# Splitting the operands of the state update into fp32r halves, with streamed C-B products and unrolled turns, in a Mamba-2 layer

**Profiler page.** How to read it: one execution, slowest core, us unless ns; L and a number is a source line. 1 busy time by engine, 2 the same in 40 slices (tenths; PEclk the granted TensorE clock), 3 DMA queues, 4 the chain that set the end, 5 groups by cost and what they waited for, 6 DMA issues and landing times. The chain is left out here.

```text
span 2615.7 us, 61034 instructions
## 1 busy us (share of the span) xinstructions
PE 2376.2 (91%) x20923; PEld 1879.6 (72%) x20924; DVE 2127.3 (81%) x4187; ACT 1743.3 (67%) x3178; POOL 1623.4 (62%) x1442
## 2 busy tenths in 40 slices
PE   3627479999999999999999999999999999999997
PEld 3525467777777777777777777777777777777775
DVE  7785378887888878888889888888888788888886
ACT  1414367776777767777777777677777777777775
POOL 3127546666666666666666666667676666666664
PEclk9958789999999999999999999999999999999999
DMA  5828650000000000000012111100000000000002
GB/s 179 310 70 222 162 113 19 16 19 17 20 12 16 13 24 11 24 12 24 11 32 82 51 39 52 51 12 24 12 24 11 25 12 24 12 16 20 16 19 66
DMA packets 97763, 123.94 MB, mean 47 GB/s; under 512 B 13392, under 2 KB 73834, under 8 KB 97002
## 3 DMA queue, kind: packets, MB, share of 16 engines
q1 hardware_dynamic: 81414, 97.78, 11.7%
q0 software_dynamic: 10256, 13.11, 3.1%
q10 hardware_dynamic: 5780, 9.02, 1.2%
HBM read 83.56 MB, written 44.71 MB: 49 GB/s over the span
## 5 line engine op out<-in xcount | busy, mean ns | idle before, releaser
L1327 POOL TENSOR_TENSOR xdec<-xdt,gr 128x512 f32<-128x512 f32 x257 | 268.2, 1044 | 755.9 <-DVE xdt L1550 722.1
L1543 DVE SCALAR_TENSOR_TENSOR conv<-psX,gr,conv 128x256 f32<-128x256 f32 x1548 | 659.7, 477 | 40.4 <-ACT conv L1409 38.9
L1425 ACT ACTIVATE psSeg<-psSeg 128x512 f32<-128x512 f32 x516 | 300.4, 582 | 422.1 <-PE psSeg L1749 419.5
L1778 PEld LDWEIGHTS psYd<-xdt,dec 128*64 128x64 f32 x8192 | 262.0, 138 | 186.8 <-issue 186.8
L1564 DVE TENSOR_TENSOR dec<-psSeg,CBT_e 128x512 f32<-128x512 f32 x516 | 352.1, 682 | 16.6 <-ACT psSeg L1425 15.8
L1344 POOL TENSOR_TENSOR y<-y,zs 128x512 f32<-128x512 f32 x256 | 331.3, 1294 | 20.1
L1341 POOL TENSOR_TENSOR y<-y,xt 128x512 f32<-128x512 f32 x256 | 330.5, 1291 | 0.0
L1610 DVE TENSOR_TENSOR acc<-acc,psSO 128x256 f32<-128x256 f32 x241 | 101.1, 420 | 254.8 <-PE psSO L1813 254.8
L1778 PE MATMUL psYd<-xdt,dec 128*64 128x64 f32 x8192 | 297.9, 226 | 1.5 <-issue 1.5
L1409 ACT ACTIVATE conv<-psX,gr 128x256 f32<-128x256 f32 x516 | 276.6, 564 | 3.9 <-issue 1.8
L1331 POOL TENSOR_TENSOR xt<-xt,gr 128x512 f32<-128x512 f32 x257 | 268.3, 1044 | 0.0
(11 more groups left out here) (265 smaller groups left out, 5488.8 us busy)
## 6 DMA issues: line engine op xcount, KB each, us to landing
wexp<-in_w_expert SPq DMA_DIRECT2D x32, 384.0 KB, 4.4
wst<-in_L_attn_W_in ACTq DMA_DIRECT2D x16, 512.0 KB, 3.6
wst<-in_L_attn_W_out SPq DMA_DIRECT2D x16, 512.0 KB, 3.9
wst<-in_L_attn_W_in SPq DMA_DIRECT2D x16, 512.0 KB, 3.7
gr<-grp_dram SPq DMA_DIRECT2D x17, 272.0 KB, 2.8
grp_dram<-grp SPq DMA_DIRECT2D x1, 4352.0 KB, 14.4
odd_dram<-zrow SPq DMA_DIRECT2D x1, 4224.0 KB, 26.9
segL<-acs_dram SPq DMA_DIRECT2D x260, 12.0 KB
```

The lines of the kernel that those rows point to most:

```text
L1327: nc.gpsimd.tensor_tensor(xdec[n % 2][:, :, :], xdt[n % 2][:, :, :], per_head(n, 2), ALU.mult).then_inc(xdec_ok, 1)
L1425: nc.scalar.activation(psSeg[:, :, :], psSeg[:, :, :], ACT.Exp).then_inc(exp_ok, 1)
L1543: nc.vector.scalar_tensor_tensor(cacc[q % 2][:, j, :], x_bank(G, q, j)[:, k:k + SEG], const(q, j, k), cacc[q % 2][:, j, :], ALU.mult, ALU. ...
L1778: mm = nc.tensor.matmul(psYd[t0:t0 + P // 2, h, :], dec[(n // SG) % 2][:, n % SG, h, t0:t0 + P // 2], xdt[n % 2][:, h, :], start=True, sto ...
```

**Timings so far.**

| | us |
|---|---|
| median of three runs | 2616.74 (2616.59 to 2617.74) |
| profiled execution, its own time | 2617.49 |
| span in its profile | 2615.7 |

**Reference program.**

```python
xn = layernorm(x)                       # x: (2, 2048, 256) f32
out = x + attn(xn) + ffn(xn)            # ffn: a routed mixture of 32 experts

# attn: 64 heads of 64, state size 128
z, xBC, dt = split(xn @ W_in, ...)
xBC = silu(causal_conv4(xBC) + conv_b)
x, Bt, Ct = split(xBC, ...)
dt = clip(softplus(dt + dt_bias), 0, 100);  A = -exp(A_log)
xdt  = x * dt
A_cs = cumsum(dt * A) within a chunk
Y_diag = einsum(C, B, exp(segsum) lower, xdt)
states = einsum('bcln,bhcl,bclhp->bchpn', Bc, exp(A_cs[-1] - A_cs), xdt)   # the product that is changed
states_in = states carried over the chunks with their decay
Y_off  = einsum(C, states_in, exp(A_cs))
y = (Y_diag + Y_off + x * D) * silu(z)
attn = rmsnorm(y) * norm_weight @ W_out
```

**Patch.** B is fetched two chunks at a time into a small stage and split: ScalarE copies its high half to fp32r, VectorE subtracts that for the low half. The decayed x goes through an f32 tile: GpSimd multiplies, ScalarE copies the high half, GpSimd subtracts for the low half. The state update becomes three fp32r products, high by high, high by low, low by high, added up in PSUM. The C-B products lie in a ring of four pairs of chunks, and each pair is fetched anew in every half turn. The ring that stages x and the final rows shrinks from four tiles to two, the first turn takes over the split of half of sequence 0's x, and all eight turns are straight code.

```diff
-        Btok, CBT = sb("Btok_e", [P, NC, NS]), sb("CBT_e", [P, NC, P])
+        Btok, CBT = sb("Btok_e", [P, 2, NC, NS], F32R), sb("CBT_e", [P, NC // 2, P])
-        ring = [sb(f"ring{i}", [P, 2 * HID]) for i in range(4)]
+        ring = [sb(f"ring{i}", [P, 2 * HID]) for i in range(2)]
-        xdt, xdec = two("xdt", [P, GH, HD]), two("xdec", [P, GH, HD])
+        xdt = two("xdt", [P, GH, HD])
+        xd, xdf = hi_lo("xd", [P, GH, HD]), sb("xdf", [P, GH, HD])
+        bst = two("bst", [P, 2, NS])
...
     def turns(eng, step):
 
-        with eng.Fori(0, TURN_B - 1) as G:
-            for n in range(STEPS):
-                step(G, n, 0)
-        for G in (TURN_B - 1, TURN_B):
+        for G in range(TURNS):
             for n in range(STEPS):
                 step(G, n, G // TURN_B)
-        with eng.Fori(TURN_B + 1, TURNS - 1) as G:
-            for n in range(STEPS):
-                step(G, n, 1)
-        for n in range(STEPS):
-            step(TURNS - 1, n, 1)
...
+            def load_b(b, j):
+
+                if b or j >= 2:
+                    sp.wait_ge(bl_ok, UNITS * b + j - 1)
+                sp.dma_start(bst[j % 2][:, :, :], v["btok_dram"][b][:, 2 * j:2 * j + 2, :]).then_inc(b_in[j % 2], 16)
+
+            def load_cbt(M):
+
+                if M >= 4:
+                    need(sp, m_ok, 4 * (M - 3))
+                j = M % UNITS
+                sp.dma_start(CBT[:, 2 * (M % 4):2 * (M % 4) + 2, :], v["cbt_dram"][M // (SEGS * TURN_B)][:, 2 * j:2 * j + 2, :]).then_inc(cbt_in[M % 4], 16)
...
                 need(pool, xdt_ok, at(G, n) + 1)
-                need(pool, st_mm, n_st(G, n - 2))
-                nc.gpsimd.tensor_tensor(xdec[n % 2][:, :, :], xdt[n % 2][:, :, :], per_head(n, 2), ALU.mult).then_inc(xdec_ok, 1)
+                need(pool, xdl_ok, at(G, n))
+                nc.gpsimd.tensor_tensor(xdf[:, :, :], xdt[n % 2][:, :, :], per_head(n, 2), ALU.mult).then_inc(xdec_ok, 1)
+
+            def low_dec(G, n):
+
+                need(pool, xdh_ok, at(G, n) + 1)
+                nc.gpsimd.tensor_tensor(xd[lo][:, :, :], xdf[:, :, :], xd[hi][:, :, :], ALU.subtract).then_inc(xdl_ok, 1)
...
                 nc.gpsimd.tensor_tensor(y[n % 2][:, :, :], y[n % 2][:, :, :], xt[n % 2][:, :, :], ALU.add).then_inc(v2_ok, 1)
+                low_dec(G, n + 1)
                 need(pool, v2_ok, at(G, n) + 1)
...
+            def high_dec(G, n):
+
+                need(act, xdec_ok, at(G, n) + 1)
+                need(act, st_mm, n_st(G, n - 1))
+                nc.scalar.copy(xd[hi][:, :, :], xdf[:, :, :]).then_inc(xdh_ok, 1)
+
+            def b_high(b, j):
+
+                act.wait_ge(b_in[j % 2], 16 * (UNITS // 2 * b + j // 2 + 1))
+                if b:
+                    need(act, st_mm, n_st(TURN_B - 1, NC + 2 * j + 1))
+                nc.scalar.copy(Btok[:, 0, 2 * j:2 * j + 2, :], bst[j % 2][:, :, :]).then_inc(bh_ok, 1)
...
                     decay(G, n + 3, 0)
-                    if isinstance(G, int) and G == TURN_B and n == 2:
+                    high_dec(G, n + 1)
+                    if G == TURN_B and n == 2:
...
                     silu_z(G, n + 2)
+                    high_dec(G, n + 1)
...
+            def b_low(b, j):
+
+                dve.wait_ge(bh_ok, UNITS * b + j + 1)
+                nc.vector.tensor_tensor(Btok[:, 1, 2 * j:2 * j + 2, :], bst[j % 2][:, :, :], Btok[:, 0, 2 * j:2 * j + 2, :], ALU.subtract).then_inc(bl_ok, 1)
...
-                nc.vector.tensor_tensor(d, psSeg[:, :, :], CBT[:, chunk(n), :].unsqueeze(1).to_broadcast([P, HH, P]), ALU.mult).then_inc(m_ok, 1)
+                nc.vector.tensor_tensor(d, psSeg[:, :, :], CBT[:, chunk(n) % (NC // 2), :].unsqueeze(1).to_broadcast([P, HH, P]), ALU.mult).then_inc(m_ok, 1)
...
+                if G == 0 and n < 2 * (UNITS - 4) and even:
+                    unit_low(4 + n // 2)
+                if G == 0 and n < 2 * (UNITS - 2) and even:
+                    b_low(0, 2 + n // 2)
...
-                need(pe, xdec_ok, at(G, n) + 1)
+                if n % 2 == 0 and (G == 0 and n < NC or new_seq(G, n)):
+                    pe.wait_ge(bl_ok, UNITS * (G // TURN_B) + n // 2 + 1)
+                need(pe, xdl_ok, at(G, n) + 1)
                 need(pe, acc_ok, at(G, n))
-                nc.tensor.matmul(psSO[:, :], Btok[:, chunk(n), :], flat(xdec[n % 2]), start=True, stop=True).then_inc(st_mm, 1)
+                for i, (w, x) in enumerate(PASSES):
+                    mm = nc.tensor.matmul(psSO[:, :], Btok[:, w, chunk(n), :], flat(xd[x]), start=(i == 0), stop=(i == 2))
+                mm.then_inc(st_mm, 1)
...
-            pe.wait_ge(rest_in, 48)
-            pe.wait_ge(xl_ok, UNITS)
+            pe.wait_ge(rest_in, 16)
```

More of the change, by code:

```diff
@@ L1078, in scan @@
 def scan(nc, sem, v):
-    (ident, ssq, xn, CT, Btok, CBT, acc, wx, wz, wo, wst, gr, segR, segL, cacc, xs, zs, dec, xt, xdt, xdec, S, Sd, y, yT, junk, flat,
+    (ident, ssq, xn, CT, Btok, CBT, acc, wx, wz, wo, wst, gr, segR, segL, cacc, xs, zs, dec, xt, xdt, xd, xdf, bst, S, Sd, y, yT, junk, flat,
      psX, psZ, psT, psSO, psSeg, psYo, psYd, STEPS, TURNS, SEGS, HH, TU, CREDIT, ring, ve, rt, r0) = (v[n] for n in (
-         "ident ssq xn CT Btok CBT acc wx wz wo wst gr segR segL cacc xs zs dec xt xdt xdec S Sd y yT junk flat "
+         "ident ssq xn CT Btok CBT acc wx wz wo wst gr segR segL cacc xs zs dec xt xdt xd xdf bst S Sd y yT junk flat "
          "psX psZ psT psSO psSeg psYo psYd STEPS TURNS SEGS HH TU CREDIT ring ve rt r0").split())
@@ L1091, in scan @@
         "x_mm", "z_mm", "seg_mm", "xt_mm", "yo_mm", "yd_mm", "st_mm", "yt_mm", "op_mm")]
-    tap0, x_ok, z_ok, exp_ok, xt_ok, yth_ok, sq_ok, wh_ok = act_sems = [s(n) for n in (
-        "tap0", "x_ok", "z_ok", "exp_ok", "xt_ok", "yth_ok", "sq_ok", "wh_ok")]
+    tap0, x_ok, z_ok, exp_ok, xt_ok, yth_ok, sq_ok, wh_ok, xdh_ok = act_sems = [s(n) for n in (
+        "tap0", "x_ok", "z_ok", "exp_ok", "xt_ok", "yth_ok", "sq_ok", "wh_ok", "xdh_ok")]
     tap, conv, xdt_ok, m_ok, u_ok, v_ok, s_ok, acc_ok, ytl_ok, wol_ok = dve_sems = [s(n) for n in (
         "tap", "conv", "xdt_ok", "m_ok", "u_ok", "v_ok", "s_ok", "acc_ok", "ytl_ok", "wol_ok")]
-    xdec_ok, sd_ok, xD_ok, v2_ok, yf_ok, wl_ok = pool_sems = [s(n) for n in ("xdec_ok", "sd_ok", "xD_ok", "v2_ok", "yf_ok", "wl_ok")]
+    xdec_ok, xdl_ok, sd_ok, xD_ok, v2_ok, yf_ok, wl_ok = pool_sems = [s(n) for n in (
+        "xdec_ok", "xdl_ok", "sd_ok", "xD_ok", "v2_ok", "yf_ok", "wl_ok")]
+    bh_ok, bl_ok = s("bh_ok"), s("bl_ok")
+    b_in = [s(f"b_in{i}") for i in range(2)]
+    cbt_in = [s(f"cbt_in{i}") for i in range(4)]
     acc_zero, cleared, rest_in, xh_ok, xl_ok, g0_hi, g0_lo, g0_out = (s(n) for n in (
@@ L1100, in scan @@
     acc_out = [s(f"acc_out{i}") for i in range(2)]
-    u_in = [s(f"u_in{i}") for i in range(4)]
+    u_in = [s(f"u_in{i}") for i in range(2)]
     pair_in = [s(f"pair_in{j}") for j in range(NC // 2)]
@@ L1124, in scan @@
     heads = lambda a: a[:, 0:GC].rearrange("p (h d) -> p h d", h=GH)
-    ahead = lambda G: isinstance(G, int) and G == 0
-    new_seq = lambda G, n: isinstance(G, int) and NC * 2 * TURN_B <= NC * 2 * G + n < NC * 2 * TURN_B + NC
+    ahead = lambda G: G == 0
+    new_seq = lambda G, n: NC * 2 * TURN_B <= NC * 2 * G + n < NC * 2 * TURN_B + NC
     unit = lambda a, m: a[:, :, KC - 1 + m * SEG:KC - 1 + (m + 1) * SEG]
[L1129 to L1132, removed]
+    ring_x = lambda m: ring[m % 2][:, :].rearrange("p (k t) -> p k t", k=KT)
+    kept = lambda j: ring[0][:, :].rearrange("p (c d) -> p c d", d=HID)
+    ring_r = lambda j: ring[1][:, :].rearrange("p (c d) -> p c d", d=HID)
+    halves = [wst[:, 0:512], wst[:, 512:], flat(xt[0]), flat(xt[1]), flat(xdt[0]), flat(xdt[1])]
     w0_parts = [[w[p][:, k, :] for p in (hi, lo)] for w in (wx, wz[0]) for k in range(KT)]
@@ L1156, in x_bank @@
     def x_bank(G, q, j):
-        return flat((psYo, psYd)[j]) if ahead(G) and q % 2 else psX[:, j, :]
+        return flat((psYo, psYd)[j]) if ahead(G) and q < 4 and q % 2 else psX[:, j, :]
     def per_head(n, kind):
@@ L1196, in load_unit @@
             def load_unit(b, m):
-                if b or m >= 4:
-                    sp.wait_ge(xl_ok, UNITS * b + m - 3)
-                sp.dma_start(ring_x(m), v["xn_dram"][b][:, :, m * SEG:(m + 1) * SEG]).then_inc(u_in[m % 4], 16)
+                if b or m >= 2:
+                    sp.wait_ge(xl_ok, UNITS * b + m - 1)
+                sp.dma_start(ring_x(m), v["xn_dram"][b][:, :, m * SEG:(m + 1) * SEG]).then_inc(u_in[m % 2], 16)
             def load_pair(j):
@@ L1207, in load_pair @@
                 need(sp, st_mm, n_st(G, n))
-                need(sp, m_ok, 2 * at(G, n) + 2)
                 c = slice(2 * j, 2 * j + 2)
                 sp.dma_start(CT[:, j * SEG:(j + 1) * SEG], v["ct_dram"][1][:, j * SEG:(j + 1) * SEG]).then_inc(pair_in[j], 16)
-                sp.dma_start(Btok[:, c, :], v["btok_dram"][1][:, c, :]).then_inc(pair_in[j], 16)
```

(93 more changed lines are left out.)

**After the run.** New time over old: 1.0081, so slower.

| kernel | median us of four runs | lowest to highest |
|---|---|---|
| before | 2616.66 | 2615.86 to 2617.74 |
| after | 2638.23 | 2636.29 to 2638.9 |

The kernel became slower: the ratio after to before is 1.0081, with a 95% interval of 1.0063 to 1.0098. The profiled execution of after took 2637.74 us, its span is 2636.0 us.

What follows compares the result with a forecast made beforehand. The prediction took TensorE to bound the scan, busy over 97% of nearly every stretch. From 2616.7 us it took 5 us for state updates and 12 us for straight turns: about 2600 us, range 2560 to 2632.

Steps and rivals of the forecast that it cites:

- The saving on TensorE: State update as three fp32r products instead of a two-pass f32 matmul: 0.15 to 0.2 us saved in each of 240 updates.
- The price of the copy: New ScalarE copy of the decayed x: like the wz_hi cast, 0.64 us long, 0.5 us to the next start.
- The end of the chain: Odd steps: the ScalarE-delayed chain ends at VectorE's weighting, 0.45 us of slack before TensorE's decay product.
- steps with little slack: Steps with weight casts: the copy gives back all of TensorE's saving, against about 0.3 of 0.4 us per two steps elsewhere.
- 5 us of gain in the steady steps: What the cheaper state updates still gain, of 36 to 48 us if all showed, after the copy's delay.
- The rival that the prediction named: Longer ScalarE chain delays TensorE 0.3 us beyond the saving in 128 step pairs: 38 us, 2643 us; slower given 0.23.
- The straight turns: Straight code removes the loop turn, where TensorE waits 2.04 us: 2 to 3 us at five places, 12 us.
- GpSimd's subtraction: The extra GpSimd subtraction in the state update's operand was to fit GpSimd's idle time.
- a saving of 3 us: At the kernel's start: dropping the up-front B and x copies saves some 3 us.
- equal cost of the smaller ring: The smaller ring was to cost as much as dropping the up-front copies saves, some 3 us.

**Why the prediction was wrong.**

The main cause, shown: the kernel became 0.8% slower because the new copy of the decayed x on ScalarE stands, in odd steps, ahead of the exp and the first tap for which VectorE waits. Copy on ScalarE and subtraction on GpSimd both left out, the kernel took 2596.3 us; the copy put back alone, 2631.5 us; the same copy moved behind that tap, 2595.8 us. Before took 2616.7 us, after 2638.2 us.

- **The saving on TensorE held.** The forecast was 0.15 to 0.2 us for each state product. The traces show 0.16 us in an even step (decay product to transposes, 1.55 us before and 1.39 us after).
- **The price of the copy held.** Taken as 0.5 us to the next start from the cast of a weight, it is 0.51 us (2452.91 to 2453.42). In even steps it fell into idle time, as forecast.
- **The end of the chain was wrong, and this is the step that failed.** The prediction let the delayed chain end at VectorE's weighting of the decay, with 0.45 us of slack ahead of TensorE's decay product. In four of the eight pairs of steps in a group of heads (the second, fourth, seventh and eighth) that product indeed waits for nothing in after, and in the pair traced the copy held VectorE back by 0.28 us, not by 0.5 us. But VectorE goes on with hardly a gap, through four taps, the second weighting, x times dt and the two sums of y, to the sum of the state, and that sum frees the PSUM bank for TensorE's output product, y by W_out. There the slack of before was 0.27 us (2446.09 to 2446.36), while the sum came later by the copy and TensorE came earlier by the saving. After has 0.53 us between the last x product and the output product where before had 0.24 us. A pair of steps that would take 16.9 to 17.0 us without the copy takes 17.3 us with it, and 17.1 us in the kernel before.
- **The loss does not stop at the saving.** In steps with little slack the prediction let the copy eat the saving and no more. With the copy put back alone, TensorE in the first, third and fifth pair does wait mainly at the decay product, and these pairs become longer than without the change: 16.9, 17.8 and 18.1 us in after, 16.5, 17.3 and 17.9 us with straight turns alone. They make up 1.15 us of the 2.5 us that the copy costs a group; the other 1.35 us come at the output product.
- **So the size was wrong too.** The forecast left 5 us of gain in the steady steps. A steady turn takes 276.3 us with straight turns alone and 279.7 us after: 3.4 us lost, 27 us in eight turns. The rival that the prediction named, a longer ScalarE chain that delays TensorE by 0.3 us beyond the saving in each pair, is what happened; it was given 2643 us. In steady turns it is 0.2 us a pair, and most of the rest of the loss came in the turns where B and x are split.
- **The straight turns came out near the forecast, in part by luck.** 12 us were forecast, as 2 to 3 us at five places, and straight turns alone gave 17 us (2598.1 against 2615.2 us). The traces show three places that cost more each: the first pair of steps behind a loop turn took 21.9, 22.4 and 19.9 us, and 16.5 to 16.6 us in straight code. Where a loop ends and straight code follows nothing shows (16.6 and 16.5 us). TensorE had stood idle for 2.0 to 2.1 us at each of the three loop turns, and behind the first two, the dearer ones, its granted clock was 0.50 for 6.8 us. The Trainium skill says on its page "Runtime: NRT & Kernel Launch", section "Instruction fetch mechanics", that a taken branch to code that is not already loaded has to wait for its fetch; the trace agrees in that the wait is put down to issue and is gone without the loop, and does not itself show the fetch.
- **GpSimd's subtraction fitted its idle time in most pairs, as forecast, but it was not free.** Alone it cost 12 us (2608.3 against 2596.3 us), beside the copy about 7 us (2638.2 against 2631.5 us, from two sessions). In a steady turn it is 0.6 us; turns 0, 3 and 4, where B and x are split, grew by 2.4, 3.6 and 1.8 us. Besides, 28 of VectorE's products of x and dt last 1.0 to 1.2 us instead of 0.68 us, some 9 us of VectorE's time; TensorE shows it in the seventh pair of a group (17.3 against 17.0 us).
- **Fetching and splitting during the turns had no term in the sum.** At the start a saving of 3 us was set against an equal cost of the smaller ring; no run shows either, as the first fetch of the scan's decay rows comes anywhere from 343.7 to 349.0 us into the seven traces, latest in before and in the kernel with neither copy nor subtraction. In that last kernel the turns where B and x are split and the sequence changes (0, 3 and 4) spend about 10 of the 13 us that the cheaper products gain in eight turns.

The parts add up: straight turns -17, cheaper products less the fetching and splitting -2, the copy +35, the subtraction +7, together +23 us; measured were +21.6 us.

The second half of turn 3, where sequence 1's B and x are split, grows most with the subtraction. Its third pair takes 20.0 us after and 19.9 us with the subtraction alone, against 18.8 us with neither. ScalarE waits there 2.7 and 2.6 us for a fetched tile of x instead of 1.6 us, TensorE waits 1.5 and 1.8 us for the weighting behind it instead of 0.8 us, and then its granted clock is about 0.50 for 3.4 us, where it stays at 1.00 with neither. Why that fetch is waited for longer is not settled, nor why the sixth pair took 20.8 and 20.4 us against 19.4 us.

**What to carry to other kernels.**

When a new instruction goes into an engine that looks 67% busy, look at where in its order it stands: behind what other engines wait for it can cost nothing, ahead of it a good part of its length (here 35 us in 128 pairs, 0.27 us for a copy of 0.51 us). Follow a delayed chain past the first consumer, to the last buffer that it frees on the bounding engine, and take the smallest slack on the way; a saving on the bounding engine eats that slack as well. Changes that come together should be priced one by one: here 17 us from unrolled turns hid nearly half of a loss of 35 us.

**What the runs showed of the hardware.**

Three fp32r products of 128x512 took little less than one f32 product in two passes: with the z pass behind them 1.24 us (2457.74 to 2458.98), against 1.32 us (1249.84 to 1251.16).

VectorE's product of x and dt, which reads two SBUF tiles, was held by a GpSimd product. In the timeline of after:

```profile
2432.73 1.05 POOL L1354 TENSOR_TENSOR Sd<-S,gr 128x512 f32<-128x512 f32 x1
2433.34 1.00 DVE L1595 TENSOR_TENSOR xdt<-xt,gr 128x512 f32<-128x512 f32 x1
```

The GpSimd product ends at 2433.78, and VectorE's at 2434.34, 0.56 us later; undisturbed it takes 0.68 us. All 28 of the longer ones in after began 0.4 to 0.6 us behind such a GpSimd product and ended some 0.55 us after it. In the kernel before all 256 of the scan took 0.68 us, and no GpSimd product ran beside them. The Trainium skill, page "SBUF — State Buffer", section "Who interferes with whom", says that a VectorE instruction with two SBUF inputs contends with GpSimd instructions that read SBUF, and that the one that comes first holds the other. The trace agrees: GpSimd's product started 0.61 us earlier.

At this place a wait of TensorE cost more than itself: the first four output products take 0.58 us to the next group where they had waited for S (2462.31 to 2462.89), and 0.48 us where they had not (1254.20 to 1254.68 in before).

TensorE's granted clock fell to 0.50, the lower of its two levels (1.2 and 2.4 GHz), behind two of the three loop turns of before: TensorE had been idle for 2.04 and 2.05 us, and the clock stayed there for 6.8 us each time. Behind the third, with 2.09 us idle, it stayed at 1.00, and the pair of steps there was 2.0 to 2.5 us shorter than the other two.
